# Summing the last two exponentials of each attention group on TensorE instead of VectorE, with a reordered step table

## The chip, the cores and the metric

The kernel runs on the 8 cores of one Trainium2 chip, four cores to a die. Every core runs the same program on its own 256 of the 2 x 1024 rows, and no core talks to another. The metric is device microseconds of the slowest core, from the start of the execution to its end.

## The reference

Two branches read the same normalised input and are multiplied at the end: a multi-query attention over all 1024 rows of a batch (called global below), and two layers of local attention with a feed-forward part. In short:

```
xn = layernorm(x)                                   # [2, 1024, 128]
# global branch: 8 heads of 64, one shared key and value head
q = l2norm((layernorm(xn) * g) @ Wq) ; k, v = split((layernorm(xn) * g) @ Wkv)
attn = softmax(16 * q @ k.T)                        # per head, 1024 keys
s = layernorm(concat_heads(attn @ v) @ Wout) * out_g
# local branch, twice: attention in windows of 64 rows, then a gated feed-forward part
x1 = y + local_attention(rotary(l2norm(q), l2norm(k)), v) @ wo
y  = x1 + (a * gelu(g)) @ w2,  a, g = split(layernorm(shift(x1)) @ w1)
out = x + s * silu(y)
```

The change is in the softmax of the global branch: the sum over 1024 keys that divides `exp(scores) @ v`.

## The kernel before

**One table sets all orders.** SCHEDULE is a list of steps such as `ascores.12`. Each of the five engines walks the same list and runs the part of a step that is its own, so the table sets the program order on every engine. Between engines there are only semaphore waits written at each step. There is no planner at run time: what stands first in an engine's program blocks what stands behind it.

**The global branch.** A core owns two tiles of 128 rows (OWN = 2) and works in micro-steps of 4 heads x 128 rows = 512 columns (MICRO) against one tile of 128 keys. Eight key tiles (SLOTS = 8) make a group, and there are four groups: 32 micro-steps numbered 0 to 31, group u being 8u to 8u + 7. For micro-step m:

- `ascores.m` (L1018): two f16 matmuls into one of two PSUM buffers psS. It needs the exponential of m - 2 to be done.
- `aexp.m` (L621, ScalarE): the exponential into slot m % 8 of the ring p32. It waits until the old contents, those of m - 8, are used up.
- `avalues.m` (L1034): two matmuls with 64 stationary columns each, the exponentials times the values, accumulated over the group in the left half of psV.
- `add.m`: the running sum of exponentials for the denominator. GpSimd adds slots 0 to 5 into pool_sum (L549, five additions a group).

In groups 0 to 2, VectorE adds slots 6 and 7 (L800) into dve_sum, and `join.u` (L805) adds pool_sum to it. Then `sums.u` (L1049) multiplies dve_sum by a matrix of ones, which adds up the 128 key rows: two matmuls, one for each half of psV's rows. In the last group there is no join: `sums.3` multiplies pool_sum, slot 6 and slot 7 by the ones one after the other, six matmuls. `divide.u` (L811, L812, VectorE) takes the reciprocal and scales. `alinear` and `ystats` follow after every second group.

**The local branch** runs between these steps: `project` and `projectv` (L1094, L1110), rotary on VectorE and GpSimd (`cosine`, `sine`, `rotate`, `norm`), `T` (L1121, transposes), `scores` (L1132 to L1142), `exp` (L671, ScalarE), `probs` (L1147), `values` (L1161), `output` (L1172), then the feed-forward part `shift`, `mstats`, `mroot`, `mnorm`, `turnh`, `copyh`, `up`, `gelu`, `gate`, `down`, `store`. `fill` (L1010) are matmuls on zeros without any use of their result. The end of the kernel is the last feed-forward part together with `sums.3`, `divide.3`, `alinear.1`, `ystats.1`, `ynorm.1`, `ogain`, `otanh` and `oput`.

In the profile a f32 matmul shows as two MATMUL records, so an `avalues` step has four records and `sums.0` four; a f16 matmul shows as one. The profile drops buffer numbers from names: p is p32, gT, x, h and so on likewise.

Of the kernel before, what the change touches and what calls it, by code (L numbers as in the profile page):

```python
# [9 lines left out]
SLOTS = 8  # L10
# [3 lines left out]
    xstats.0 xroot.0 xnorm.0 scale.0 scalecopy.0 turnx.0 early.0 lanes.0 project.0 xstats.1 project.1 fill.2  # L14
    fill.1 projectv.0 raw.0 square.0 square.1 raw.1 table.0 xroot.1 sine.0 lengths.0 root.0 cosine.0 lengths.1
    xnorm.1 rotate.0 cosine.1 turnx.1 scale.1 norm.0 lanes.1 sine.1 root.1 acopy.0 early.1 keep.0 expready.0
    T.0 project.2 rotate.1 xstats.2 norm.1 table.1 xroot.2 projectv.1 copyqk.0 acopy.1 scalecopy.1 q.0
    square.2 raw.2 T.1 qsq.0 copyqk.1 project.3 lengths.2 root.2 bound.0 cosine.2 scores.0 square.3 raw.3
    xnorm.2 aturn.2 acopy.2 kv.0 sine.2 sine.3 lengths.3 cosine.3 maximum.0 maximum.1 qlen.0 exp.0 keep.1
    fill.3 exp.1 rotate.2 norm.2 project.4 ksq.0 vcopy.0 weights.0 weights.1 qroot.0 root.3 rotate.3 qunit.0  # L20
    klen.0 norm.3 square.4 probs.0 probs.1 copyprobs.0 copyprobs.1 raw.4 values.0 values.1 take.0 T.2 take.1
    T.3 qhigh.0 copyqk.2 copyqk.3 project.5 qlow.0 lengths.4 kroot.0 kunit.0 raw.5 qT.0 qTcopy.0 scores.1
    square.5 khigh.0 fill.4 output.0 q.1 table.2 cosine.4 table.3 sine.4 root.4 maximum.2 maximum.3 klow.0
    residual.0 lengths.5 root.5 sine.5 exp.2 exp.3 kT.0 weights.2 weights.3 qsq.1 kTcopy.0 cosine.5 qlen.1
    rotate.4 rotate.5 norm.4 norm.5 projectv.2 probs.2 probs.3 copyprobs.2 copyprobs.3 values.2 values.3
    keep.2 take.2 take.3 ascores.0 fill.1 output.1 kTcopy.1 ascores.1 aexp.0 aexp.1 ascores.2 aexp.2 qroot.1
    table.4 residual.1 qunit.1 shift.0 mstats.0 mroot.0 qhigh.1 qlow.1 mnorm.0 ascores.3 ascores.4 aexp.3
    aexp.4 T.4 ascores.5 ascores.6 copyqk.4 expready.1 aexp.5 aexp.6 T.5 turnh.0 qT.1 ascores.7 copyh.0 up.0
    gelu.0 nroot.0 add.1 add.2 kvals.0 add.3 add.4 add.5 copyqk.5 up.1 gelu.1 qTcopy.1 ascores.8 gate.0 gate.1
    up.2 gelu.2 gate.2 scores.2 down.0 maximum.4 maximum.5 store.0 avalues.0 avalues.1 avalues.2 turnx.2  # L30
    aexp.7 exp.4 aexp.8 ascores.9 ascores.10 early.2 lanes.2 exp.5 weights.4 weights.5 project.6 probs.4
    project.7 raw.6 sine.6 square.6 lengths.6 root.6 probs.5 avalues.3 avalues.4 avalues.5 avalues.6 aexp.9
    raw.7 square.7 copyprobs.4 values.4 copyprobs.5 take.4 aexp.10 values.5 avalues.7 take.5 cosine.6 add.7
    join.0 sums.0 rotate.6 norm.6 ascores.11 T.6 aexp.11 copyqk.6 project.8 ascores.12 square.8 aexp.12
    ascores.13 aexp.13 add.9 sine.7 add.10 add.11 output.2 raw.8 sine.8 ascores.14 aexp.14 rowscores.0
    lengths.7 divide.0 lengths.8 residual.2 rowmax.0 cosine.7 ascores.15 ascores.16 projectv.3 rowexp.0
    expready.2 aexp.15 rowweights.0 root.7 root.8 ascores.17 add.12 add.13 rowturn.0 avalues.8 avalues.9
    avalues.10 avalues.11 avalues.12 aexp.16 keep.3 rowcopy.0 rowvalues.0 ascores.18 aexp.17 aexp.18 rowtake.0
    rotate.7 cosine.8 rotate.8 add.15 norm.7 norm.8 T.7 ascores.19 shift.1 mstats.1 ascores.20 rowoutput.0
    join.1 avalues.13 avalues.14 avalues.15 sums.1 mroot.1 mnorm.1 rowresidual.0 divide.1 aexp.19 aexp.20  # L40
    copyqk.7 ascores.21 turnh.1 copyh.1 aexp.21 projectv.4 ascores.22 T.8 up.3 alinear.0 gelu.3 geluready.0
    geluready.1 geluready.2 copyqk.8 keep.4 gate.3 up.4 up.5 gelu.4 gelu.5 ystats.0 gate.4 gate.5 scores.3
    maximum.6 aexp.22 down.1 store.1 ascores.23 ascores.24 turnx.3 exp.6 avalues.16 avalues.17 early.3
    maximum.7 lanes.3 exp.7 table.5 add.17 add.18 add.19 add.20 yroot.0 add.21 weights.6 ynorm.0 weights.7
    project.9 project.10 probs.6 projectv.5 raw.9 square.9 aexp.23 raw.10 probs.7 copyprobs.6 ascores.25
    keep.5 aexp.24 square.10 copyprobs.7 values.6 avalues.18 avalues.19 avalues.20 avalues.21 avalues.22
    sine.9 cosine.9 lengths.9 root.9 sine.10 add.23 rotate.9 join.2 lengths.10 root.10 cosine.10 rotate.10
    norm.9 norm.10 avalues.23 values.7 sums.2 ascores.26 take.6 aexp.25 ascores.27 take.7 aexp.26 aexp.27
    output.4 residual.4 T.9 T.10 ascores.28 ascores.29 shift.2 divide.2 mstats.2 copyqk.9 copyqk.10 scores.4
    aexp.28 aexp.29 ascores.30 aexp.30 maximum.8 maximum.9 add.25 add.26 add.27 mroot.2 add.28 mnorm.2 add.29  # L50
    avalues.24 avalues.25 avalues.26 avalues.27 avalues.28 ascores.31 turnh.2 avalues.29 exp.8 exp.9 weights.8
    weights.9 copyh.2 probs.8 up.6 gelu.6 up.7 gelu.7 probs.9 copyprobs.8 copyprobs.9 gate.6 up.8 gelu.8
    gate.7 gate.8 values.8 values.9 down.2 store.2 ogain.0 take.8 take.9 output.5 avalues.30 residual.5
    shift.3 mstats.3 mroot.3 mnorm.3 aexp.31 avalues.31 sums.3 divide.3 turnh.3 otanh.0 copyh.3 up.9 up.10
    up.11 gelu.9 gelu.10 gelu.11 alinear.1 gate.9 gate.10 gate.11 ystats.1 down.3 yroot.1 oput.0 ynorm.1
    store.3 ogain.1 geluready.3 otanh.1 oput.1
# [7 lines left out]
def gated_mqa_local_block(nc, x, consts_in, masks_in, identh_in, rope_in, scales_in, vec_in, wq, wkv, wout, wqkv, wo, w1, w2, out):  # L64
# [14 lines left out]
    P = 128  # L79
# [19 lines left out]
    OWN = 2  # L99
# [11 lines left out]
    RING = 8  # L111
    POOL_SLOTS = 6
    DVE_ADDS = SLOTS - POOL_SLOTS - 1
# [10 lines left out]
    with ExitStack() as ctx:  # L124
        def sb(name, shape, dt=f32):
            return ctx.enter_context(nc.sbuf_tensor(name, shape, dt))

        def sem(name):
            return ctx.enter_context(nc.semaphore(name))
# [58 lines left out]
        dve_sum = sb("dve_sum", [P, MICRO])  # L188
# [98 lines left out]
        a_dve_added = sem("a_dve_added")  # L287
        a_joined = sem("a_joined")
# [114 lines left out]

        def dve_adds(m):

            return m // SLOTS * DVE_ADDS + max(m % SLOTS - POOL_SLOTS, 1)

# [69 lines left out]
        def _(pool):  # L477
# [17 lines left out]
            def do(kind, u):  # L495
# [69 lines left out]
        def _(act):  # L565
# [4 lines left out]
            def do(kind, u):  # L570
# [151 lines left out]
        def _(dve):  # L722
# [15 lines left out]
            def do(kind, u):  # L738
# [211 lines left out]
        def _(pe):  # L950
# [8 lines left out]
            def do(kind, u):  # L959
# [405 lines left out]
```

## Time and profile before

| what | value |
|---|---|
| median of 3 runs | 125.66 us (125.55 to 126.69) |
| profiled execution, slowest core | 125.53 us |
| its span from first to last instruction | 123.7 us (core 1) |
| spans of the eight cores | 121.5 to 123.7 us |
| busy: TensorE, ScalarE, VectorE, GpSimd | 92%, 73%, 70%, 64% |

The profile is one execution, seen on its slowest core, core 1. Around the span lie 125.53 - 123.7 = 1.8 us of start and end. Busy shares are averages over the whole span; the sections below look at stretches of it.

### The profile page before, as it was taken

The numbers are of one execution on the slowest core, as the hardware profiler recorded it, in microseconds if no ns is written. First come the engines' busy times: TensorE is split into PE (matmuls) and PEld (weight loads), VectorE is DVE, ScalarE is ACT, GpSimd is POOL, SyncE is SP. The second block draws the span as 40 slices with busy tenths as digits, with TensorE's granted clock in tenths as the row PEclk, the third lists the DMA queues.
The fourth block names the chain that finished last, engine by engine and source line by source line (L and its number), as shares of the span: only waits on it lengthen the run. The fifth ranks groups of instructions, "written<-read, shape, count | busy, mean of one in ns | idle before, by whom it ended". The sixth has DMA issues, their size and how long they took to land.

```text
span 123.7 us, 2923 instructions; the slowest of 8 cores (121.5 to 123.7 us)
## 1 busy us (share of the span) xinstructions
PE 113.6 (92%) x982; PEld 71.3 (58%) x982; DVE 87.0 (70%) x206; ACT 90.3 (73%) x243; POOL 79.8 (64%) x89
## 2 busy tenths in 40 slices
PE   6979999798999998999999999999999999899750
PEld 2333254566766765684566467586467765696630
DVE  0432999999888983365899694867798687424882
ACT  4033479799999998999968655399995569983710
POOL 5224996896988919992699996997089977001010
PEclk9999999999999999999999999999999999999998
DMA  4699999612000110000000003003001000000000
GB/s 63 181 220 272 329 280 281 201 32 56 0 5 3 42 43 0 5 0 0 0 5 0 3 0 90 3 0 90 0 0 42 0 5 0 0 8 0 0 20 22
DMA packets 4994, 7.12 MB, mean 58 GB/s; under 512 B 690, under 2 KB 2866, under 8 KB 4980
## 3 DMA queue, kind: packets, MB, share of 16 engines
q1 hardware_dynamic: 4980, 6.94, 21.0%
q8 instruction: 8, 0.13, 0.4%
q14 instruction: 6, 0.05, 0.1%
HBM read 5.37 MB, written 0.13 MB: 44 GB/s over the span
## 4 chain that ended last, share of the span: by engine, by line
PE 66%; ACT 18%; issue 8%; DVE 4%; POOL 1%; POOLq 0%; ACTq 0%; DVEq 0%
PE psS L1018 10%; PE psV L1034 9%; ACT pr L671 6%; PE psX L1240 4%; PE psX L1094 4%; PE psS L956 4%; PE psY L1161 3%; PE psZ L1110 3%; PE psZ L1172 3%; PE psY L1141 3%; PE psX L1250 3%; PE psY L1121 3%; PE psX L1090 2%; PE psY L1147 2%; POOL frs L514 1%
## 5 line engine op out<-in xcount | busy, mean ns | idle before, releaser
L621 ACT ACTIVATE p<-psS 128x512 f32<-128x512 f32 x32 | 18.7, 608 | 6.4 <-PE psS L1018 4.4
L557 POOL TENSOR_TENSOR rot<-raw,table 128x256 f32<-128x256 f32 x22 | 16.0, 750 | 8.8 <-ACT raw L630 8.8
L549 POOL TENSOR_TENSOR pool_sum<-pool_sum,p 128x512 f32<-128x512 f32 x16 | 20.3, 1269 | 1.6
L514 POOL TENSOR_TENSOR rn<-ss,neg_half 128x8 f32<-128x8 f32 x11 | 18.4, 1674 | 1.5 <-DVE ss L849 1.5
L1018 PE MATMUL psS<-qT,kT 128*128 128x512 f16 x64 | 17.9, 380 | 0.1
L1034 PE MATMUL psV<-p,a_values 128*64 128x256 f32 x128 | 16.1, 386 | 0.0
L671 ACT ACTIVATE pr<-psY,less 128x128 f32<-128x128 f32 x40 | 14.1, 382 | 0.0
L514 POOL TENSOR_TENSOR frs<-f_var,neg_half 128x1 f32<-128x1 f32 (+1 forms) x4 | 3.1, 784 | 13.1 <-DVE f_var L910 13.1
L1034 PEld LDWEIGHTS psV<-p,a_values 128*64 128x64 f32 x128 | 8.2, 136 | 4.6 <-issue 1.0
L927 DVE SCALAR_TENSOR_TENSOR gT<-psX,vec,gT 128x128 f32<-128x128 f32 (+3 forms) x11 | 4.0, 384 | 8.0 <-ACT gT L711 8.0
L849 DVE TENSOR_REDUCE ss<-sq 128x8 f32<-128x512 f32 x11 | 7.5, 681 | 2.8 <-ACT sq L635 2.7
L1018 PEld LDWEIGHTS psS<-qT,kT 128*128 128x128 f16 x64 | 5.2, 99 | 6.6 <-issue 5.0
L671 ACT ACTIVATION_READ_ACCUMULATOR pr<-psY,less 128x1 f32 x40 | 8.9, 222 | 0.0
L630 ACT ACTIVATE raw<-psX 128x512 f32<-128x512 f32 x11 | 6.7, 610 | 2.6 <-PE psX L1092 2.4
L1240 PE MATMUL psX<-h2T,w_sb 128*128 128x128 f32 (+3 forms) x44 | 7.5, 308 | 1.1 <-ACT h2T L702 0.5
L1094 PE MATMUL psX<-wqkv_sb,hT 128*128 128x512 f32 x16 | 8.2, 604 | 0.2 <-DVE rqk L865 0.2
L858 DVE TENSOR_TENSOR psX<-psX,rot 128x512 f32<-128x512 f32 x11 | 7.5, 693 | 0.7 <-POOL rot L557 0.6
L854 DVE TENSOR_TENSOR psX<-psX,table 128x512 f32<-128x512 f32 x11 | 7.6, 691 | 0.3 <-ACT sq L635 0.2
L865 DVE SCALAR_TENSOR_TENSOR rqk<-rn,psX 128x512 f32<-128x512 f32 x11 | 7.3, 683 | 0.4 <-POOL rn L514 0.2
L870 DVE TENSOR_REDUCE less<-psY 128x4 f32<-128x512 f32 x10 | 6.5, 685 | 1.4 <-PE psY L1142 1.4
L1240 PEld LDWEIGHTS psX<-h2T,w_sb 128*128 128x128 f32 (+1 forms) x44 | 5.8, 181 | 2.5 <-issue 1.2
L635 ACT ACTIVATE sq<-psX 128x512 f32<-128x512 f32 x11 | 6.7, 613 | 0.7 <-PE psX L1092 0.6
(188 smaller groups left out, 290.0 us busy)
## 6 DMA issues: line engine op xcount, KB each, us to landing
v_mix<-v_own SPq DMA_DIRECT2D x11, 128.0 KB, 2.3
wqkv_sb<-in_wqkv SPq DMA_DIRECT2D x3, 256.0 KB, 5.8
wqkv_sb<-in_wqkv SPq DMA_DIRECT2D x1, 768.0 KB, 10.6
w_sb<-in_w SPq DMA_DIRECT2D x1, 682.0 KB, 8.5
wo_sb<-in_wo SPq DMA_DIRECT2D x2, 256.0 KB, 9.4
w_sb<-in_w SPq DMA_DIRECT2D x1, 384.0 KB, 8.6
x_in<-in_x SPq DMA_DIRECT2D x2, 128.0 KB, 3.2
rope<-in_rope SPq DMA_DIRECT2D x2, 128.0 KB, 5.5
```

The source lines that it names most:

```text
L514: pool.tensor_tensor(dst, src, neg_half[:, 0:src.shape[1]], ALU.pow).then_inc(roots_done, 1)
L549: pool.tensor_tensor(pool_sum[:, :], before_it, p32[:, u % RING, :], ALU.add).then_inc(a_pool_added, 1)
L557: final = pool.tensor_tensor(dst[:, :, :, a:a + hd], src[:, :, :, c:c + hd], sines[:, :, :, a:a + hd], ALU.mult)
L621: act.activation(p32[:, u % RING, :], psS[:, u % 2, :], ACT.Exp, scale=ATT_SCALE).then_inc(a_exps, 1)
L671: final = act.activation(pr[:, u % 2, cols], psY[:, u % 2, cols], ACT.Exp, bias=less[:, u % 2, h:h + 1], accum_out=weight_sum[:, u % 2, h: ...
L849: DVE.tensor_reduce(ss[:, u % 2, :], heads(sq[:, u % 2, :]), AX.X, ALU.add).then_inc(roots_asked, 1)
L854: DVE.tensor_tensor(halves(psX, u), halves(psX, u), turns_of(u, 0), ALU.mult).then_inc(f_cosines, 1)
L858: DVE.tensor_tensor(psX[:, u % 2, :], psX[:, u % 2, :], rot[:, u % 2, :], ALU.add).then_inc(f_rotated, 1)
L1018: final = PE.matmul(psS[:, u % 2, :], kT16[:, t, part, :], qT16[:, j, g * GROUP:(g + 1) * GROUP, :], start=(part == 0), stop=(part == 1))
L1034: final = PE.matmul(psV[r * HALF:(r + 1) * HALF, 0:MICRO // 2], a_values[:, t, :], pair_halves(p32[:, u % RING, :], r), start=(t == 0), st ...
L1094: final = PE.matmul(dst, rows(0, P), w[:, s, :, :], **one)
L1240: final = PE.matmul(up_at(c, g)[0:rows, k * n * P:(k + 1) * n * P], w1_sb[:, l, at:at + rows], h2T[:, 0:n * P], **one)
```

## The change

`add` for slots 6 and 7 and `join` are removed in groups 0 to 2 (six VectorE instructions), with their two semaphores and dve_sum. `sums.u` has one form for all groups, that of the last group before: pool_sum, slot 6 and slot 7 are each multiplied by the ones, six matmuls. Two waits change: the first GpSimd addition of a group waits for the `sums` of the group before instead of its `join`, and an exponential that overwrites slot 6 or 7 waits for `sums` instead of the VectorE addition. The step table is written in another order throughout; the steps in it are otherwise the same.

```diff
 SCHEDULE = [(step.split(".")[0], int(step.split(".")[1])) for step in """
-    xstats.0 xroot.0 xnorm.0 scale.0 scalecopy.0 turnx.0 early.0 lanes.0 project.0 xstats.1 project.1 fill.2
+    xstats.0 xroot.0 xnorm.0 scale.0 turnx.0 lanes.0 early.0 project.0 fill.2 scalecopy.0 raw.0 square.0
...
                     if u % SLOTS == 1:
-                        need(pool, a_joined, u // SLOTS)
+                        need(pool, a_sums, u // SLOTS)
                         before_it = p32[:, (u - 1) % RING, :]
...
                         if old % SLOTS < POOL_SLOTS:
                             act.wait_ge(a_pool_added, pool_adds(old))
                         else:
-                            act.wait_ge(a_dve_added, dve_adds(old))
+                            act.wait_ge(a_sums, old // SLOTS + 1)
...
-                elif kind == "add" and u % SLOTS > POOL_SLOTS:
-
-                    dve.wait_ge(a_exps, u + 1)
-                    if u % SLOTS == POOL_SLOTS + 1:
-                        need(dve, a_sums, u // SLOTS)
-                        before_it = p32[:, (u - 1) % RING, :]
-                    else:
-                        dve.wait_ge(a_dve_added, dve_adds(u) - 1)
-                        before_it = dve_sum[:, :]
-                    DVE.tensor_tensor(dve_sum[:, :], before_it, p32[:, u % RING, :], ALU.add).then_inc(a_dve_added, 1)
-                elif kind == "join":
-
-                    dve.wait_ge(a_dve_added, (u + 1) * DVE_ADDS)
-                    dve.wait_ge(a_pool_added, (u + 1) * (POOL_SLOTS - 1))
-                    DVE.tensor_tensor(dve_sum[:, :], dve_sum[:, :], pool_sum[:, :], ALU.add).then_inc(a_joined, 1)
...
                 elif kind == "sums":
 
-                    parts = [dve_sum[:, :]]
-                    if u < OWN * HEAD_GROUPS - 1:
-                        pe.wait_ge(a_joined, u + 1)
-                    else:
-                        pe.wait_ge(a_pool_added, (u + 1) * (POOL_SLOTS - 1))
-                        pe.wait_ge(a_exps, (u + 1) * SLOTS)
-                        parts = [pool_sum[:, :]] + [p32[:, m % RING, :] for m in range(u * SLOTS + POOL_SLOTS,
-                                                                                     (u + 1) * SLOTS)]
+                    pe.wait_ge(a_pool_added, (u + 1) * (POOL_SLOTS - 1))
+                    pe.wait_ge(a_exps, (u + 1) * SLOTS)
+                    parts = [pool_sum[:, :]] + [p32[:, m % RING, :] for m in range(u * SLOTS + POOL_SLOTS,
+                                                                                 (u + 1) * SLOTS)]
```

The order moves at three places that the prediction speaks of. On TensorE, around `sums.0`, the rows before are these (psV from p and a_values is `avalues`, psY from prT is `values`, psY from pr is `probs`):

```order
L1147 MATMUL psY<-consts,pr 128x128 x4
L1034 MATMUL psV<-p,a_values 64x256 x8
L1161 MATMUL psY<-prT,v_mix 64x64 x2
...
L1034 MATMUL psV<-p,a_values 64x256 x2
L1049 MATMUL psV<-dve_sum,ones 64x256 x2
L1018 MATMUL psS<-qT,kT 128x512 x2
```

And in the changed kernel:

```order
L1120 MATMUL psY<-consts,pr 128x128 x4
L1011 MATMUL psV<-p,a_values 64x256 x8
L1022 MATMUL psV<-pool_sum,ones 64x256 x2
L1022 MATMUL psV<-p,ones 64x256 x4
L1134 MATMUL psY<-prT,v_mix 64x64 x2
...
L995 MATMUL psS<-qT,kT 128x512 x2
```

`sums.0` grows from two matmuls to six and stands ahead of `values.4` instead of behind `values.5`; `sums.1` and `sums.2` grow in the same way.

On ScalarE, in the first third of the program, the rows around the last `acopy` (aT) and the first local exponentials (pr) before are these; v_own is `keep.1`, k_sq is `ksq.0`:

```order
L630 ACTIVATE raw<-psX 128x512
L585 ACTIVATE aT<-psS,vec 128x512
L671 ACTIVATE pr,weight_sum<-psY,less 128x128 x4
L642 ACTIVATE v_own<-psZ 128x512
L671 ACTIVATE pr,weight_sum<-psY,less 128x128 x4
L589 ACTIVATE k_sq<-psS 128x512
```

And in the changed kernel:

```order
L622 ACTIVATE raw<-psX 128x512
L634 ACTIVATE v_own<-psZ 128x512
L577 ACTIVATE aT<-psS,vec 128x512
L663 ACTIVATE pr,weight_sum<-psY,less 128x128 x8
L581 ACTIVATE k_sq<-psS 128x512
```

`keep.1` stands ahead of `acopy.2` instead of between the two local exponentials.

On ScalarE at the end of the program, before (oT is `take`, p is `aexp`, e_tanh is `otanh`, h2T is `copyh.3`):

```order
L682 ACTIVATE oT<-psY 128x256 x2
L621 ACT_TABLE_LOAD
L621 ACTIVATE p<-psS 128x512
L716 ACTIVATE e_tanh<-x 128x128
L702 ACTIVATE h2T<-psX,vec 128x128
```

And in the changed kernel:

```order
L674 ACTIVATE oT<-psY 128x256 x2
L613 ACT_TABLE_LOAD
L613 ACTIVATE p<-psS 128x512
L708 ACTIVATE e_tanh<-x 128x128
L613 ACTIVATE p<-psS 128x512
L694 ACTIVATE h2T<-psX,vec 128x128
```

Two exponentials, `aexp.30` and `aexp.31`, stand behind the last load of the exponential's table instead of one; correspondingly `ascores.30` and `ascores.31` stand behind `turnh.2` on TensorE, and 29 instead of 30 `ascores` steps stand ahead of `scores.4`.

## Rows read from the trace of the kernel before

**Rows 1.** Busy time by engine in three stretches, core 1
```profile
40.70:101.60 60.90, 60.37 (x576) 39.56 (x577) 44.40 (x98) 49.01 (x127) 46.75 (x43) 1.00 0.07 17
0.00:40.70 40.70, 36.86 (x262) 20.07 (x262) 29.79 (x73) 28.41 (x81) 29.04 (x43) 1.00 0.54 146
101.60:123.70 22.10, 16.34 (x150) 11.71 (x146) 12.77 (x36) 12.83 (x36) 4.00 (x5) 0.98 0.03 7
```
**Rows 2.** Chain that ended last: start us, us, what, late in the first stretch
```profile
47.15 0.19 issue
47.34 0.83 DVE h L917 x3
...
92.84 2.59 PE psV L1034 x24
95.43 0.47 PE psY L1161 x16
95.90 0.43 PE psV L1049 x4
```
**Rows 3.** Groups of instructions by line: the additions
```profile
L549 POOL TENSOR_TENSOR pool_sum<-pool_sum,p 128x512 f32<-128x512 f32 x16 | 20.3, 1269 | 1.6
L805 DVE TENSOR_TENSOR dve_sum<-dve_sum,pool_sum 128x512 f32<-128x512 f32 x3 | 2.1, 688 | 0.0
L800 DVE TENSOR_TENSOR dve_sum<-p 128x512 f32<-128x512 f32 x3 | 2.0, 681 | 0.0
```
**Rows 4.** Timeline of TensorE at the end: start us, duration us, what
```profile
108.20 0.64 PE L1240 MATMUL psX<-h2T,w_sb 128*85 128x128 f32 x4 [0.54 <-DVE gT L927]
...
113.26 0.60 PE L1049 MATMUL psV<-pool_sum,ones 128*64 128x256 f32 x4
113.69 1.03 PE L1049 MATMUL psV<-p,ones 128*64 128x256 f32 x8
114.85 0.33 PE L1226 MATMUL psX<-consts,h 128*128 128x128 f32 x1
```
**Rows 5.** Chain that ended last: an ascores step, and the avalues steps 8 to 12
```profile
68.33 0.43 PE psS L1018 x2
...
71.73 2.31 PE psV L1034 x20
```
**Rows 6.** Timeline of ScalarE in the first third
```profile
23.66 0.69 ACT L585 ACTIVATE aT<-psS,vec 128x512 f32<-128x512 f32 x1 [0.84 <-PE psS L972]
25.66 0.60 ACT L642 ACTIVATE v_own<-psZ 128x512 f32<-128x512 f32 x1
```
**Rows 7.** Timeline of TensorE and VectorE in the first third
```profile
27.34 1.10 PE L1094 MATMUL psX<-wqkv_sb,hT 128*128 128x512 f32 x2 [0.20 <-DVE rqk L865]
30.65 0.69 DVE L865 SCALAR_TENSOR_TENSOR rqk<-rn,psX 128x512 f32<-128x512 f32 x1
34.67 1.29 DVE L870 TENSOR_REDUCE less<-psY 128x4 f32<-128x512 f32 x2 [0.36 <-PE psY L1142]
```
**Rows 8.** Timeline of ScalarE and VectorE at the end
```profile
111.66 0.60 ACT L621 ACTIVATE p<-psS 128x512 f32<-128x512 f32 x1
112.16 0.30 ACT L716 ACTIVATE e_tanh<-x 128x128 f32<-128x128 f32 x1
114.45 0.34 DVE L917 TENSOR_SCALAR h<-psX,f_stats,frs 128x64 f32<-128x64 f32 x1
114.77 1.76 DVE L811 RECIPROCAL rden<-psV 128x256 f32<-128x256 f32 x1
```
**Rows 9.** Timeline of VectorE and GpSimd around the first two sums
```profile
65.01 1.75 DVE L811 RECIPROCAL rden<-psV 128x256 f32<-128x256 f32 x1
73.38 2.68 POOL L549 TENSOR_TENSOR pool_sum<-pool_sum,p 128x512 f32<-128x512 f32 x2
```
**Rows 10.** Timeline of TensorE, first of core 0, then of core 1
```profile
39.85 0.60 PE L1018 MATMUL psS<-qT,kT 128*128 128x512 f16 x2
41.75 0.61 PE L1018 MATMUL psS<-qT,kT 128*128 128x512 f16 x2
```

More of the change, by code:

```diff
@@ L13 @@
 SCHEDULE = [(step.split(".")[0], int(step.split(".")[1])) for step in """
-    xstats.0 xroot.0 xnorm.0 scale.0 scalecopy.0 turnx.0 early.0 lanes.0 project.0 xstats.1 project.1 fill.2
-    fill.1 projectv.0 raw.0 square.0 square.1 raw.1 table.0 xroot.1 sine.0 lengths.0 root.0 cosine.0 lengths.1
-    xnorm.1 rotate.0 cosine.1 turnx.1 scale.1 norm.0 lanes.1 sine.1 root.1 acopy.0 early.1 keep.0 expready.0
-    T.0 project.2 rotate.1 xstats.2 norm.1 table.1 xroot.2 projectv.1 copyqk.0 acopy.1 scalecopy.1 q.0
@@ L18 @@
[L18 to L56, printed above, removed]
+    xstats.0 xroot.0 xnorm.0 scale.0 turnx.0 lanes.0 early.0 project.0 fill.2 scalecopy.0 raw.0 square.0
+    xstats.1 table.0 xroot.1 fill.1 project.1 raw.1 expready.0 square.1 scale.1 scalecopy.1 sine.0 lengths.0
@@ new lines @@
+    root.0 sine.1 cosine.0 xnorm.1 rotate.0 lengths.1 turnx.1 projectv.0 root.1 acopy.0 early.1 lanes.1 norm.0
+    T.0 project.2 acopy.1 expready.1 keep.0 q.0 raw.2 square.2 qsq.0 copyqk.0 projectv.1 xstats.2 cosine.1
+    rotate.1 norm.1 xroot.2 table.1 lengths.2 root.2 bound.0 T.1 project.3 copyqk.1 xnorm.2 cosine.2 square.3
+    raw.3 keep.1 scores.0 sine.2 sine.3 lengths.3 cosine.3 maximum.0 maximum.1 qlen.0 rotate.2 norm.2 aturn.2
+    acopy.2 kv.0 fill.3 exp.0 exp.1 weights.0 weights.1 ksq.0 vcopy.0 project.4 qroot.0 root.3 rotate.3
@@ new lines @@
+    qunit.0 klen.0 norm.3 square.4 probs.0 probs.1 copyprobs.0 copyprobs.1 values.0 values.1 raw.4 take.0
+    take.1 T.2 T.3 qhigh.0 copyqk.2 copyqk.3 project.5 table.2 kroot.0 square.5 raw.5 lengths.4 qlow.0 qT.0
+    sine.4 kunit.0 cosine.4 lengths.5 scores.1 khigh.0 qTcopy.0 sine.5 fill.4 output.0 q.1 maximum.2 maximum.3
+    klow.0 residual.0 cosine.5 exp.2 exp.3 weights.2 weights.3 kT.0 qsq.1 kTcopy.0 projectv.2 probs.2 probs.3
+    copyprobs.2 copyprobs.3 values.2 values.3 keep.2 take.2 take.3 fill.1 ascores.0 output.1 kTcopy.1
@@ new lines @@
+    ascores.1 aexp.0 aexp.1 ascores.2 aexp.2 root.4 root.5 rotate.4 qlen.1 norm.4 rotate.5 norm.5 qroot.1
+    residual.1 qunit.1 shift.0 mstats.0 mroot.0 qhigh.1 qlow.1 mnorm.0 ascores.3 ascores.4 T.4 expready.2
+    aexp.3 aexp.4 ascores.5 ascores.6 copyqk.4 aexp.5 aexp.6 T.5 turnh.0 copyh.0 ascores.7 qT.1 up.0 up.1
+    ascores.8 aexp.7 ascores.9 gelu.0 copyqk.5 gelu.1 gate.0 up.2 gelu.2 gate.1 gate.2 qTcopy.1 nroot.0
+    kvals.0 table.3 table.4 add.1 add.2 add.3 add.4 table.5 add.5 scores.2 down.0 avalues.0 avalues.1
@@ new lines @@
+    maximum.4 maximum.5 store.0 turnx.2 lanes.2 avalues.2 avalues.3 aexp.8 early.2 project.6 ascores.10 aexp.9
+    ascores.11 project.7 exp.4 weights.4 probs.4 square.6 raw.6 exp.5 square.7 raw.7 aexp.10 copyprobs.4
+    sine.6 avalues.4 avalues.5 avalues.6 avalues.7 sums.0 values.4 ascores.12 aexp.11 take.4 lengths.6
+    weights.5 probs.5 root.6 lengths.7 cosine.6 rotate.6 norm.6 cosine.7 divide.0 T.6 aexp.12 copyqk.6
+    ascores.13 project.8 square.8 copyprobs.5 ascores.14 rowscores.0 root.7 add.9 add.10 sine.7 lengths.8
@@ new lines @@
+    rowmax.0 raw.8 rowexp.0 rowweights.0 rotate.7 norm.7 avalues.8 values.5 avalues.9 take.5 aexp.13 cosine.8
+    sine.8 root.8 aexp.14 avalues.10 avalues.11 avalues.12 avalues.13 rowturn.0 add.11 add.12 add.13
+    ascores.15 ascores.16 output.2 aexp.15 aexp.16 ascores.17 ascores.18 aexp.17 aexp.18 rowcopy.0 residual.2
+    projectv.3 T.7 ascores.19 ascores.20 rotate.8 norm.8 shift.1 mstats.1 mroot.1 mnorm.1 keep.3 rowvalues.0
+    copyqk.7 aexp.19 rowtake.0 aexp.20 geluready.0 geluready.1 avalues.14 avalues.15 sums.1 rowoutput.0
@@ new lines @@
+    rowresidual.0 divide.1 projectv.4 turnh.1 copyh.1 T.8 ascores.21 up.3 up.4 alinear.0 copyqk.8 gelu.3
+    gate.3 gelu.4 geluready.2 keep.4 geluready.3 up.5 gelu.5 ystats.0 gate.4 gate.5 scores.3 down.1 aexp.21
+    maximum.6 exp.6 ascores.22 ascores.23 store.1 turnx.3 lanes.3 maximum.7 add.17 add.18 add.19 add.20 add.21
+    yroot.0 avalues.16 avalues.17 avalues.18 avalues.19 weights.6 ynorm.0 early.3 aexp.22 exp.7 weights.7
+    project.9 ascores.24 projectv.5 probs.6 project.10 square.9 raw.9 aexp.23 copyprobs.6 keep.5 square.10
@@ new lines @@
+    raw.10 probs.7 ascores.25 copyprobs.7 sine.9 lengths.9 lengths.10 cosine.9 cosine.10 root.9 sine.10
+    root.10 rotate.9 rotate.10 norm.9 norm.10 values.6 avalues.20 avalues.21 avalues.22 avalues.23 values.7
+    sums.2 take.6 aexp.24 take.7 aexp.25 output.4 ascores.26 aexp.26 residual.4 T.9 T.10 ascores.27 ascores.28
+    shift.2 divide.2 mstats.2 copyqk.9 copyqk.10 scores.4 aexp.27 aexp.28 ascores.29 aexp.29 avalues.24
+    avalues.25 avalues.26 avalues.27 maximum.8 maximum.9 mroot.2 mnorm.2 avalues.28 turnh.2 exp.8 exp.9
@@ new lines @@
+    weights.8 weights.9 add.25 add.26 add.27 add.28 add.29 avalues.29 ascores.30 ascores.31 copyh.2 up.6
+    gelu.6 up.7 gelu.7 probs.8 probs.9 copyprobs.8 copyprobs.9 gate.6 gate.7 up.8 gelu.8 gate.8 values.8
+    values.9 take.8 take.9 down.2 output.5 store.2 ogain.0 residual.5 shift.3 mstats.3 mroot.3 mnorm.3 aexp.30
+    otanh.0 aexp.31 avalues.30 avalues.31 sums.3 turnh.3 copyh.3 up.9 up.10 up.11 gelu.9 gelu.10 gelu.11
+    divide.3 alinear.1 oput.0 gate.9 gate.10 ystats.1 gate.11 down.3 yroot.1 ynorm.1 store.3 otanh.1 ogain.1
@@ L57 @@
+    oput.1
 """.split()]
@@ L112, in gated_mqa_local_block @@
     POOL_SLOTS = 6
-    DVE_ADDS = SLOTS - POOL_SLOTS - 1
     FRONT = WINDOW_TILES - OWN
@@ L187, in gated_mqa_local_block @@
         pool_sum = sb("pool_sum", [P, MICRO])
-        dve_sum = sb("dve_sum", [P, MICRO])
         oaT = sb("oaT", [P, PAIRS, P])
@@ L286, in gated_mqa_local_block @@
         a_pool_added = sem("a_pool_added")
-        a_dve_added = sem("a_dve_added")
-        a_joined = sem("a_joined")
         a_sums = sem("a_sums")
@@ L402, in pool_adds @@
             return m // SLOTS * (POOL_SLOTS - 1) + max(m % SLOTS, 1)
-        def dve_adds(m):
-            return m // SLOTS * DVE_ADDS + max(m % SLOTS - POOL_SLOTS, 1)
         def pair_halves(t, r):
```

## Prediction

> **What bounds the kernel now.** I read the stretches first. Between 40.7 and 101.6 us TensorE is busy for 60.37 of 60.90 us, while ScalarE has 49.01, GpSimd 46.75 and VectorE 44.40; ahead of that TensorE is busy for 36.86 of 40.70 us and behind it for 16.34 of 22.10 us [rows 1]. So the kernel has three parts: a first third in which ScalarE and VectorE feed each other, a middle that belongs to TensorE, and a tail in which one feed-forward part and the last division run one step after the other.
>
> Busy time alone doesn't prove the middle. The chain of waits does: there it runs from one TensorE group to the next without a gap. 24 records of `avalues` take 2.59 us from 92.84, the `values` start at 95.43, `sums.2` at 95.90 [rows 2]. The only place where another engine is on it for longer is `mnorm.0`, 0.19 us of issue and 0.83 us of VectorE before the transposes `turnh.0` [rows 2]. 2.59 / 24 is 0.108 us a record, and 0.43 us for the four records of a step; the granted clock of the whole stretch is 1.00, the 2.4 GHz level [rows 1]. None of that is waiting drawn out into busy time.
>
> The Trainium skill ("Perfetto Trace Analysis", Identifying the Most-Contended Engine) says that matmul busy time is not a good measure of the distance to the roofline, and that weight loads should be looked at instead. By it the middle would have room: weight loads fill 39.56 of 60.90 us. The starts of the records decide otherwise here; what the rule would make of the change is rival 3.
>
> **The change part by part.**
>
> *TensorE, more sums.* In groups 0, 1 and 2 each `sums` grows from two matmuls to six, by eight records; 24 records in all, of the same shape as `avalues`. The kernel before shows the six-matmul form already in group 3: four records for pool_sum from 113.26, eight more from 113.69 [rows 4], so 0.43 us a part. By the 24 records of [rows 2] the addition is 2.59 us. All three stand ahead of `scores.4`, so all of it lies in the stretch that TensorE fills. Lower bound: less the 0.53 us that TensorE is idle there, 2.06. Upper bound: full price. I take 2.59, as the one real gap (in front of `turnh.0`) lies ahead of `sums.0` and isn't filled by it.
>
> *VectorE, six instructions gone.* Three of 0.681 and three of 0.688 us [rows 3], 4.1 us in all. VectorE is idle for 16.5 us of the middle [rows 1], and the `sums` started right behind TensorE's own work, without a wait [rows 2]. So I count nothing for it. From above nothing can be lost by it; from below, if VectorE was what fed TensorE somewhere, one addition and one join, 1.37 us.
>
> *TensorE, one step later.* Ahead of `scores.4` stand 29 `ascores` steps instead of 30. One step is 0.43 us [rows 5]. It moves behind `turnh.2`, where TensorE has a gap of 0.54 us in front of the last `up` of that part, waiting for a gate [rows 4]. So the middle is shorter by 0.43 and the tail no longer: -0.43. If the gap is needed by something else it is 0.
>
> *The first third, reordered.* ScalarE waits 0.84 us for the transposes ahead of `acopy.2`, at 22.8 to 23.66, and executes `keep.1` (0.60) two rows later, between the local exponentials [rows 6]. The new order puts `keep.1` into that wait, so the second local softmax ends some 0.5 us earlier (the 0.60 less its overlap with the next instruction). Little of that gets through: the next `project` waits for VectorE's `norm.2` (0.20 us), `T.3` needs `norm.3`, which ends at 31.34, and the next local exponentials need the maxima that start at 34.67, each of them led by a VectorE order that hardly changes here [rows 7]. The fills move ahead of `project.1`, and `turnx.1` ahead of `projectv.0`; worked through step by step with the durations of the trace, `scores.0` then starts some 0.2 us earlier. I take -0.2 on the entry into the middle; bounds -0.9 (all of the wait on `acopy.2`) and +0.5 (the fills delay `project.1`, and with it VectorE's `norm.0` by up to that).
>
> *The tail.* With `aexp.30` and `aexp.31` both behind the table load, and `otanh.0` between, ScalarE goes from 111.66 through 0.50 + 0.30 + 0.50 us [rows 8] and ends `aexp.31` near 113.0. `avalues.31` and the 1.29 us of `sums.3` then end near 114.9 instead of 114.6. Before, `mnorm.3` ended at 114.79 and let both `turnh.3` (114.85 [rows 4]) and the reciprocal (114.77 [rows 8]) start; now the sums are last, by 0.1 to 0.3. The rest of the tail hangs on that reciprocal: +0.2, bounds 0 and +0.5. That `oput.0` and `gate.11` change places on VectorE costs nothing, since `ystats.1` still waits for `alinear.1`.
>
> *The new waits.* GpSimd's first addition of a group and the exponentials of slots 6 and 7 now wait for `sums`. On GpSimd, behind that addition, stand the other four and the `sine` and `root` steps of the local branch; behind the exponentials stand ScalarE's copies for TensorE. `sums.0` comes near 64 us, when GpSimd is still at two `root` steps, and `aexp.14` comes some 6 us later: 0. `sums` itself now waits for GpSimd: the additions of group 1 end at 73.38 + 2.68 = 76.06 [rows 9], two to three us ahead of where TensorE comes to `sums.1`: 0. Tightest is `avalues.8`, which needs `divide.0` and stands ahead of `rowturn` and `output.2` in the new order. Before it started at 71.73 [rows 5] and the reciprocal at 65.01 [rows 9]; now I place `avalues.8` near 68.5 and the end of the division near 67.9. I take 0; see rival 2.
>
> Sum: 2.59 - 0.43 - 0.2 + 0.2 = +2.16 us. The profiled execution took 125.53, of which 123.7 is span and 1.8 lies around it and stays. 125.53 + 2.16 = 127.7. The profiled execution lies 0.13 below the median 125.66, which I leave out. About 1% (1.26 us) is what a measurement can tell from no change here: same reaches from 124.4 to 126.9.
>
> **The rivals.**
>
> 1. *The order pays for the sums.* The first third gives its 0.84 us [rows 6] in full, and the middle's 0.53 us of idle time closes too: 127.7 - (0.84 - 0.2) - 0.53 = 126.5. For it: nearly every step moves. Against it: from `scores.0` on ScalarE is idle for little else than that wait, and VectorE leads.
>
> 2. *A new wait on top.* `avalues.8` waits for `divide.0`, or a `sums` for the last exponential ahead of it. The price is the slip: ScalarE reaches the local exponentials of the third unit some 2 us later against TensorE than before, because `aexp.8`, `early.2` and `aexp.9` now stand ahead of them, and VectorE's `divide.0` stands behind `weights.5`, which needs them. If it slips by 1.4 us instead of my 0.6 us of room, TensorE stands still for 0.8: 128.5. It decides from the point at which `divide.0` ends behind the start of `avalues.8`.
>
> 3. *TensorE is not the bound.* If the weight-load rule above held, the sums would fit beside other work and the removed VectorE instructions would count. At the place where a join counts most that is 1.37 us [rows 3]: 125.53 - 1.4 = 124.1, faster. Against it: the starts of the records in [rows 2].
>
> 4. *The slow cores stop being slow.* Core 1 starts `ascores.0` at 41.75 and core 0 at 39.85 [rows 10], 1.9 us apart, and the time is that of the slowest. If the new order starts all cores like core 0, 127.7 - 1.9 = 125.8, and the sums would not show. Against it: the three runs of before lie at 125.55 to 126.69, so some core was late in each, and nothing in the change touches the transfers or the first matmuls.
>
> **How the numbers follow.** Forecast 0.60 (127.0 to 128.2: 2.16 with the bounds -0.7 and +0.5), rival 1 0.12, rival 2 0.15, rival 3 0.05, rival 4 0.08. The likeliest is 127.7. The range takes rivals 1 and 2 in with their spread and leaves out 3 and 4, 0.13: 126.3 to 128.9. Slower: 0.60 + 0.15 = 0.75. Same: 0.12 + 0.08 = 0.20. Faster: 0.05.
>
> **What the changed profile would show.** Right: `sums.0` to `sums.2` with twelve records each, 0.108 us apart; TensorE still busy for over 99% of the middle, which is some 2.1 us longer; `ascores.0` at 41.4 to 41.8 on the late cores; the reciprocal of `divide.3` started by TensorE, not by `mnorm.3`. Wrong: a middle of about 61 us with gaps elsewhere closed (rival 1), TensorE waiting for the division's multiplication or for p between 60 and 75 us (rival 2), or eight spans close together (rival 4). The forecast fails if the order frees more than the sums cost in the first third.

## The result, and the profile after

| | before | after |
|---|---|---|
| median of 4 runs each | 126.17 us (125.55 to 126.92) | 129.75 us (128.15 to 129.85) |
| ratio | | 1.0273, 95% interval 1.0219 to 1.0326 |
| profiled execution, its span, slowest core | 125.53, 123.7, core 1 | 129.8, 128.0, core 3 |

Slower, as forecast, but by 3.6 us at the medians and 4.3 us between the profiled executions instead of 2.16. Medians are over all executions; the ratios leave out the few slow ones (such as one of 144.22 us of the kernel with the old first third) and compare with executions of before taken alongside, whose median is 126.08 to 126.20 us. Cores begin the middle at different times in one execution, so I compare cores that start alike. The spans of the first four cores of the changed kernel (the other four take 125.3 to 127.8):

```profile
core 0: 125.5 us, clock 0.978
core 1: 127.8 us, clock 0.993
core 2: 128.0 us, clock 0.995
core 3: 128.0 us, clock 0.994
```

For every kernel below I take three lengths on one core that started early: up to the first `values.2`, from there to `scores.4` (the middle), and from `scores.4` to the end of the span. The middle is the same on all cores of a kernel to 0.14 us, and the end to 0.2, except in the two kernels below in which the clock fell. This window of after is the middle on core 0 (length, then busy us and instruction count of TensorE, its weight loads, VectorE, ScalarE, GpSimd, then clock and transfers):

```profile
38.86:101.80 62.94, 61.82 (x561) 40.61 (x562) 39.35 (x88) 48.31 (x126) 42.38 (x39) 1.00 0.07 16
```

And the same stretch of before, on its core 0:

```profile
38.75:98.48 59.73, 59.15 (x540) 38.65 (x541) 43.55 (x94) 48.55 (x127) 46.12 (x42) 1.00 0.07 17
```

The middle is 3.21 us longer, not 2.16, and TensorE is idle for 1.12 us of it instead of 0.58. The sums are what was forecast. On the chain of waits of after, `sums.0` is 12 records of 0.108 us (the four of `sums.2` in [rows 2] took 0.43):

```profile
63.00 1.88 PE psV L1011 x16
64.88 1.29 PE psV L1022 x12
```

The largest idle stretch of TensorE in the middle is new. On the timeline (start, us, engine, line, what, idle time before and its releaser) of TensorE, core 3, it stands ahead of `project.6`:

```profile
56.61 1.08 PE L1011 MATMUL psV<-p,a_values 128*64 128x256 f32 x8
...
57.99 1.08 PE L1011 MATMUL psV<-p,a_values 128*64 128x256 f32 x8
59.60 0.63 PE L1057 MATMUL psX<-wqkv_sb,hT 128*32 128x512 f32 x3 [0.52 <-issue]
```

ScalarE at the same place, same core:

```profile
54.34 1.01 ACT L602 ACTIVATE qT<-psV 128x1024 f16<-128x1024 f16 x1
57.34 1.28 ACT L613 ACT_TABLE_LOAD   x1 [1.99 <-issue]
58.64 0.60 ACT L613 ACTIVATE p<-psS 128x512 f32<-128x512 f32 x1
59.13 0.37 ACT L618 ACTIVATE hT<-psX 64x256 f32<-64x256 f32 x1
```

ScalarE stands still for 1.99 us and only then loads the exponential's table for `aexp.8`; `early.2`, which `project.6` needs, comes behind both. `aexp.8` overwrites slot 0 of p32, so it waits for `avalues.0`, the first four records at 56.61. In the old order `aexp.7` came first there, whose slot was empty. ScalarE of before, core 0: the load starts at once, `aexp.7` follows it, and `aexp.8` comes four local exponentials later, without a wait:

```profile
51.39 1.28 ACT L621 ACT_TABLE_LOAD   x1
52.68 0.60 ACT L621 ACTIVATE p<-psS 128x512 f32<-128x512 f32 x1
...
54.54 0.61 ACT L621 ACTIVATE p<-psS 128x512 f32<-128x512 f32 x1
```

At the end, TensorE and then VectorE, core 3 (against [rows 4] and [rows 8]):

```profile
116.01 0.43 PE L1189 MATMUL psX<-x,consts 128*128 128x64 f32 x2 [0.45 <-DVE x L860]
116.28 0.39 PE L1194 MATMUL psX<-x,consts 128*128 128x64 f32 x2
116.60 1.08 PE L1011 MATMUL psV<-p,a_values 128*64 128x256 f32 x8
117.51 0.60 PE L1022 MATMUL psV<-pool_sum,ones 128*64 128x256 f32 x4
```
```profile
119.02 1.76 DVE L788 RECIPROCAL rden<-psV 128x256 f32<-128x256 f32 x1 [0.42 <-PE psV L1022]
```

The reciprocal now waits for TensorE, 0.42 us. Both last `avalues` steps stand behind the statistics' matmuls (L1189, L1194), and TensorE is idle for 0.45 us ahead of those. Before, `avalues.30` ran there, core 1:

```profile
111.61 0.65 PE L1034 MATMUL psV<-p,a_values 128*64 128x256 f32 x4
...
112.19 0.43 PE L1216 MATMUL psX<-x,consts 128*128 128x64 f32 x2
```

### The profile page after: what moved, and what is told of

It is laid out like the page before. It is cut to its first block, busy times and chain, and to the rows that moved or that the text cites. A ratio compares the mean times of both kernels' runs of the same rounds, so it can differ in the third digit from the quotient of the medians.

```text
span 128.0 us, 2963 instructions; the slowest of 8 cores (125.3 to 128.0 us)
## 1 busy us (share of the span) xinstructions
PE 117.1 (92%) x1006; PEld 73.4 (57%) x1006; DVE 83.4 (65%) x200; ACT 90.7 (71%) x243; POOL 79.3 (62%) x89
## 4 chain that ended last, share of the span: by engine, by line
PE 58%; issue 7%; ACT 7%; DVE 4%; POOL 1%; POOLq 0%; DVEq 0%; ACTq 0%
PE psV L1011 11%; PE psS L995 10%; PE psX L1213 4%; PE psX L1067 4%; PE psY L1134 3%; PE psV L1022 3%; PE psZ L1145 3%; PE psY L1094 3%; PE psX L1223 3%; PE psZ L1083 2%; ACT pr L663 2%; PE psY L1120 2%; PE psY L1114 2%; POOL frs L506 1%; ACT raw L622 1%
## 5 line engine op out<-in xcount | busy, mean ns | idle before, releaser
L541 POOL TENSOR_TENSOR pool_sum<-pool_sum,p 128x512 f32<-128x512 f32 x16 | 21.0, 1313 | 3.5 <-ACT p L613 1.6
L549 POOL TENSOR_TENSOR rot<-raw,table 128x256 f32<-128x256 f32 x22 | 15.5, 727 | 7.7 <-ACT raw L622 7.4
L854 DVE TENSOR_TENSOR pr<-pr,weight_sum 128x512 f32<-128x512 f32 x10 | 7.2, 720 | 0.3
## 6 DMA issues: line engine op xcount, KB each, us to landing
v_mix<-v_own SPq DMA_DIRECT2D x11, 128.0 KB, 2.3
x_in<-in_x SPq DMA_DIRECT2D x2, 128.0 KB, 3.8
rope<-in_rope SPq DMA_DIRECT2D x2, 128.0 KB, 6.1
```

The costliest lines, as they stand in the source:

```text
L541: pool.tensor_tensor(pool_sum[:, :], before_it, p32[:, u % RING, :], ALU.add).then_inc(a_pool_added, 1)
L549: final = pool.tensor_tensor(dst[:, :, :, a:a + hd], src[:, :, :, c:c + hd], sines[:, :, :, a:a + hd], ALU.mult)
```

## The experiments

Theory A: the sums cost their records, 2.59 us, and the rest of the loss is the order. Theory B: the sums cost more than their records, and the order nothing. The table gives, from the starts of `values.2` and `scores.4` and the span, the three lengths on one early core; each kernel's section has its median and ratio.

| kernel | first third | middle | end | span |
|---|---|---|---|---|
| before | 38.75 | 59.73 | 23.3 | 121.8 |
| after | 38.86 | 62.94 | 23.7 | 125.5 |
| sums alone | 39.13 | 62.33 | 23.3 | 124.8 |
| order alone | 38.84 | 61.97 | 23.7 | 124.5 |
| after, one part | 38.80 | 61.23 | 23.7 | 123.7 |
| after, first third of before | 38.68 | 62.92 | 23.7 | 125.3 |
| after, table load moved | 38.73 | 62.03 | 23.7 | 124.5 |
| before, one step later | 38.33 | 59.31 | 23.8 | 121.4 |
| the same, otanh.0 last | 38.51 | 59.31 | 23.7 | 121.5 |
| before, filled start | 38.31 | 59.73 | 23.4 | 121.4 |
| best version | 38.27 | 59.30 | 23.7 | 121.3 |

**Sums alone.**

The code of after, in the order of before without its six steps:

```diff
-    take.5 cosine.6 add.7
-    join.0 sums.0 rotate.6
+    take.5 cosine.6 sums.0 rotate.6
...
```

> The changed code with the order of before: only the sums move to TensorE, nothing else changes place. Theory A (the sums cost their records, the rest of the loss is the order): the middle grows by 24 records of 0.108 us, 2.59 us, nothing waits for ScalarE ahead of project.6, and the first third and the tail stay as in the kernel before; 125.7 + 2.6 = 128.3 us. Theory B (the sums cost more than their records, because they stand in the way of others, and the order is worth nothing): 129.2 to 129.8 us, nearly all of the changed kernel's time.

128.74 us, ratio 1.0202 (1.0160 to 1.0245). The middle on core 1:

```profile
39.13:101.46 62.33, 61.79 (x565) 40.39 (x566) 40.46 (x88) 48.59 (x127) 45.61 (x42) 1.00 0.07 16
```

2.60 us longer than before, against 24 x 0.108 = 2.59, and the idle time of TensorE is 0.54 (0.58 before). VectorE is busy for 3.09 us less, and nothing of that comes back. Theory A, and the term of the forecast, hold to 0.01 us.

**Order alone.**

The code of before, in the order of after with six steps added where VectorE is idle in after:

```diff
-    turnx.2 lanes.2 avalues.2
+    turnx.2 lanes.2 add.7 join.0 avalues.2
-    rotate.8 norm.8 shift.1
+    rotate.8 norm.8 add.15 join.1 shift.1
-    sine.9 lengths.9 lengths.10
+    sine.9 lengths.9 add.23 join.2 lengths.10
```

> The code of before (slots 6 and 7 added by VectorE) in the changed order, with the additions and joins put into VectorE's idle places. Theory A: the new order alone costs 0.7 in the first third, about 1.0 in the middle and nothing net at the end (0.43 less ahead of scores.4, 0.43 more behind the last sums): 125.7 + 1.3 to 1.8 = 127.0 to 127.5 us. Theory B: 125.5 to 126.1 us.

128.87 us, ratio 1.0215 (1.0180 to 1.0251): the order costs as much as the sums, well over what I expected. The middle is 2.24 us longer, the end 0.4. So the two prices don't add: 2.60 + 2.24 is 4.84, and together they cost 3.21, 1.63 less. Theory B is gone, and A was incomplete.

**After, with one part of the sums.** (Slots 6 and 7 are left out of the sums of groups 0 to 2.)

```diff
+                    parts = parts if u == OWN * HEAD_GROUPS - 1 else parts[:1]
                     for i, part in enumerate(parts):
```

> The changed kernel, but in groups 0, 1 and 2 the sums take GpSimd's part alone (slots 6 and 7 are left out of those denominators): 24 records fewer on TensorE, all orders and waits the same. Theory A: 2.59 us less than the changed kernel, 129.75 - 2.6 = 127.15 us, still slower than before by what the order costs. Theory B: 126.2 us or less.

128.19 us, ratio 1.0182 (1.0134 to 1.0230). Without 24 records the middle is 1.71 us shorter than in after, not 2.59. TensorE's timeline shows where the other 0.88 went, core 6, behind `sums.0`:

```profile
62.18 0.60 PE L1019 MATMUL psV<-pool_sum,ones 128*64 128x256 f32 x4
63.14 0.34 PE L1131 MATMUL psY<-prT,v_mix 128*64 128x64 f32 x4 [0.36 <-ACT prT L665]
...
65.01 0.66 PE L1091 MATMUL psY<-consts,rqk 128*128 128x128 f32 x4 [0.20 <-DVE rqk L838]
```

`values.4` now waits for ScalarE's copy and `T.6` for VectorE. In after neither wait is there; yet `T.6` starts 26.21 us behind `values.2` here and 26.20 in after. So all that `sums.0` saves is lost at this place, while `sums.1` and `sums.2` gave 0.86 and 0.75. In the new order ScalarE and VectorE are late here, and in the changed kernel the longer `sums.0` covers the lateness. That is 0.88 of the 1.63 by which the prices don't add. The other 0.74 is what VectorE's six instructions cost in the new order (order alone 61.97, this kernel 61.23, with as many records on TensorE); it shows on TensorE only behind the second and the third join.

**After, with the first third of before.**

All steps that after has ahead of `ascores.0`:

```diff
-    xstats.0 xroot.0 xnorm.0 scale.0 turnx.0 lanes.0 early.0 project.0 fill.2 scalecopy.0 raw.0 square.0
+    xstats.0 xroot.0 xnorm.0 scale.0 scalecopy.0 turnx.0 early.0 lanes.0 project.0 xstats.1 project.1 fill.2
...
```

> The changed kernel with the steps ahead of ascores.0 in the order of before. Theory A: values.2 starts near 40.65 on a late core as in before instead of 41.33, the middle and the tail keep their lengths, 129.75 - 0.7 = 129.05 us. Rival: something later (the four steps of the middle that wait for VectorE and ScalarE) takes the time back, 129.6 to 129.8 us.

129.57 us, ratio 1.0272 (1.0231 to 1.0313). My expectation failed. `values.2` begins at 38.38 to 41.45 on the eight cores, in after at 38.66 to 41.43, in before at 38.46 to 40.65. From `scores.0` to `values.2` it is 18.94 us here, 18.98 in after and 18.94 in before, each on its early core. So the order of the first third is worth 0.1 us, and the 0.68 us by which the slowest profiled core of after began later is the spread between cores, which the kernel with the old first third has too.

**After, with the table load in the wait.**

```diff
-    ascores.4 T.4 expready.2 aexp.3
+    ascores.4 T.4 aexp.3
-    gate.1 gate.2 qTcopy.1 nroot.0
+    gate.1 gate.2 qTcopy.1 expready.2 nroot.0
```

> The changed kernel with one instruction moved: the dummy exponential that stood behind T.4, where its table was loaded already, now stands behind the last copy ahead of aexp.8, so that the table load lies in the wait of aexp.8 for avalues.0 and not behind it. Theory (the slot-0 wait of aexp.8 with the load behind it makes early.2 late, and that is TensorE's 0.52 us ahead of project.6): the gap goes, and values.2 to scores.4 shrinks from 62.94 to 62.3 to 62.45 us on every core; 129.75 - 0.55 = 129.2 us. Rival (the 0.52 us is only where a later wait shows first): the gap goes, but probs.4, values.4 or T.6 wait as long, 62.85 to 62.95 us.

128.91 us, ratio 1.0226 (1.0192 to 1.0260). ScalarE on core 1:

```profile
52.77 1.28 ACT L684 ACT_TABLE_LOAD   x1
54.06 0.20 ACT L684 ACTIVATE warm_exp<-warm 128x1 f32<-128x1 bf16 x1
54.76 0.60 ACT L609 ACTIVATE p<-psS 128x512 f32<-128x512 f32 x1 [0.49 <-issue]
55.50 0.38 ACT L614 ACTIVATE hT<-psX 64x256 f32<-64x256 f32 x1
```

Its TensorE, same core:

```profile
54.01 1.08 PE L1007 MATMUL psV<-p,a_values 128*64 128x256 f32 x8
...
56.41 0.63 PE L1053 MATMUL psX<-wqkv_sb,hT 128*32 128x512 f32 x3
```

The load lies in the wait and `aexp.8` starts 0.75 us after the start of `avalues.0`; in the changed kernel it was the load that started 0.73 us after it (57.34 against 56.61). So the wait for slot 0 was not the cost: it is still there, and the load behind it is what came too late. The 0.52 us ahead of `project.6` are gone, and the middle falls to 62.03: 0.91 us, more than that gap. Compared from start to start, what stands ahead of `project.6` is 0.58 us shorter and what stands behind it 0.33, in pieces of at most 0.09 us at `probs`, `T` and `projectv`. I take these for smaller waits of the same late ScalarE, as one moved instruction removes them all; no row names ScalarE for each. Of the 0.91, 0.63 was idle time of TensorE (1.12 to 0.49) and 0.28 was counted as busy (61.82 to 61.54), so the busy share hides a part of such waiting. Against the sums alone the order now saves 0.30 in the middle, which is the step that is taken out of it (0.43) less 0.13 that I can't place.

**Before, with one step later.** The first try also moved a dummy Gelu.

The kernel before with the order of after from `scores.4` on. More moves than the expectation below says: `avalues.30` goes behind the statistics' matmuls, for one, and `divide.3` behind the last `up`.

```diff
-    T.9 T.10 ascores.28 ascores.29 shift.2
+    T.9 T.10 ascores.28 shift.2
...
-    scores.4 aexp.28 aexp.29 ascores.30 aexp.30
+    scores.4 aexp.27 aexp.28 ascores.29 aexp.29
...
-    output.5 avalues.30 residual.5 shift.3 mstats.3 mroot.3 mnorm.3 aexp.31 avalues.31 sums.3
+    output.5 store.2 ogain.0 residual.5 shift.3 mstats.3 mroot.3
+    mnorm.3 aexp.30 otanh.0 aexp.31 avalues.30 avalues.31 sums.3
```

> The kernel before with the changed order from scores.4 on: ascores.29 moves behind it, aexp.30 behind the table load, nothing else changes. My prediction's terms: -0.43 ahead of scores.4 and +0.2 behind it, 126.0 us. Theory now: the step that is taken out of the middle makes ScalarE wait for ascores.29, so aexp.30 no longer fits ahead of the local exponentials and ends the sums later: values.2 to scores.4 59.73 to 59.30, scores.4 to the end 23.33 to 23.70, sum -0.05 us, 126.15 us.

129.69 us, ratio 1.0280 (1.0240 to 1.0320). My slip: `geluready.3` had come ahead of `scores.4`. ScalarE on core 1, and the wait on TensorE that followed:

```profile
98.27 1.28 ACT L691 ACT_TABLE_LOAD   x1
99.56 0.20 ACT L691 ACTIVATE warm_exp<-warm 128x1 f32<-128x1 bf16 x1
99.77 1.28 ACT L618 ACT_TABLE_LOAD   x1
101.06 1.08 ACT L618 ACTIVATE p<-psS 128x512 f32<-128x512 f32 x2
```
```profile
101.81 0.59 PE L1015 MATMUL psS<-qT,kT 128*128 128x512 f16 x2 [2.19 <-ACT p L618]
```

One dummy instruction of 0.2 us in the wrong place costs two table loads and 2.19 us of TensorE. A second kernel had the slip too:

> As the run with one step later on the kernel before, and otanh.0 behind aexp.31 on ScalarE instead of ahead of it. Theory (aexp.31 ends the last sums, and those the reciprocal): the last exponential and the reciprocal come 0.2 us earlier than there, scores.4 to the end 23.5, 59.3 + 23.5 against 59.73 + 23.33 of before, -0.26 us, 125.95 us. Rival (mnorm.3 or something else holds the reciprocal): no better than that run.

129.56 us, 1.0278 (1.0236 to 1.0321); it tells nothing of `otanh.0`. Both again, with `geluready.3` where it stood before:

> The run with one step later again, without its slip: there a dummy Gelu (geluready.3) had also come ahead of scores.4, and its two table loads of 1.28 us held ScalarE and with it TensorE for 2.19 us. Now geluready.3 stands at the end as in the kernel before. Theory: values.2 to scores.4 59.73 to 59.30, scores.4 to the end 23.33 to 23.70, net -0.05 us, 126.05 us. My prediction's terms: -0.43 + 0.2, 125.9 us, with the end at 23.53.

126.05 us, ratio 0.9994 (0.9974 to 1.0015). In the mean of the eight cores the middle is shorter by 0.43 and the end longer by 0.38: no gain, as the theory had it. For the cause the next kernel is needed.

```diff
-    mnorm.3 aexp.30 otanh.0 aexp.31 avalues.30 avalues.31 sums.3
+    mnorm.3 aexp.30 aexp.31 otanh.0 avalues.30 avalues.31 sums.3
```

> As that, with otanh.0 behind aexp.31. Theory: scores.4 to the end 23.50 instead of 23.70, the middle the same, 125.85 us. Rival (mnorm.3 holds the reciprocal): 23.70.

126.16 us, ratio 0.9996 (0.9972 to 1.0020). The rival was right that it changes nothing, though `mnorm.3` isn't the reason. ScalarE and then TensorE, core 1:

```profile
109.09 1.09 ACT L617 ACTIVATE p<-psS 128x512 f32<-128x512 f32 x2
```
```profile
109.56 0.44 PE L1212 MATMUL psX<-x,consts 128*128 128x64 f32 x2 [0.45 <-DVE x L879]
109.83 0.39 PE L1217 MATMUL psX<-x,consts 128*128 128x64 f32 x2
110.15 1.08 PE L1030 MATMUL psV<-p,a_values 128*64 128x256 f32 x8
111.06 0.60 PE L1045 MATMUL psV<-pool_sum,ones 128*64 128x256 f32 x4
```

From 109.56 on TensorE works without a pause. Not the last exponential ends the sums, but TensorE's own row. `avalues.30`, 0.43 us, lost its place in the 0.45 us gap and now lies on the path; that fits the 0.38, though no kernel put it back alone. The step is taken out of the full stretch and put into another one that is full.

**Before, with a filled start.** An attempt at the other thing that sets the time, the late cores.

```diff
-    project.0 xstats.1
+    fill.2 project.0 xstats.1
```

> The kernel before with two more filling matmuls ahead of project.0, where TensorE is idle for 0.78 us on cores that then run at the 1.2 GHz level until 14 to 19 us. Theory (that idle time is what lets the clock fall, and the late cores are the ones on which it stays low): all cores start values.2 at 38.4 to 38.9 us and the time is 123.7 to 124.2 us. Rival (the wait for the weights' transfer behind it decides): the spread of 38.5 to 42 us stays and the time is 125.7 to 127 us.

125.49 us, ratio 0.9956 (0.9932 to 0.9980). Less than the theory said: the cores of the profiled execution start `values.2` at 38.31 to 40.52, in before at 38.46 to 40.65. The spans and granted clocks of all executions in the ratio tell which lateness went. In those of before, 47 of 136 cores have a mean granted clock of 0.973 or less, and such a core is the slowest in 14 of 17 executions. With the filled start none of 88 cores is below 0.984. The other late cores stayed: 32 of the 88 take 123.1 us or more. On one of them, core 6 of the profile (`values.2` at 40.44), the gap is filled, but its matmuls are slower than those of core 2 already ahead of it (1.05 us at 6.57 against 0.59 at 6.16). Why, no run here shows. So the theory holds for one kind of late core and not for the other.

**The best version** has this and the two edits at the end (the order of after from `scores.4` on, and `otanh.0` behind `aexp.31`):

> As that, with two filling matmuls ahead of project.0: the version that should beat both kernels. The two gains add up: 125.49 measured with the filling matmuls alone, less 0.25, so 125.2 us; the fastest cores at 121.2 us of span.

125.64 us, ratio 0.9975 (0.9958 to 0.9992). Seven of its eight cores lie between 121.2 and 122.0, one is late:

```profile
core 5: 123.4 us, clock 0.986
core 6: 121.2 us, clock 0.998
```

So both versions with the filled start are faster than the changed kernel, and a little faster than the one before (0.44% and 0.25%, intervals just below 1, less than the 1% that I had counted as telling). The edits at the end add nothing: 125.64 against the 125.2 that I expected.

## Why the prediction was wrong

- *TensorE, more sums*: +2.59 forecast, +2.60 measured. Right. The weight-load rule of the Trainium skill ("Perfetto Trace Analysis", Identifying the Most-Contended Engine) would have left room for them; here weight loads fill 38.65 of 59.73 us and the sums cost their full price. Rival 3 is out.
- *VectorE, six instructions gone*: 0 forecast; 3.09 us less busy, none of it in the time. Right in the old order. In the new one VectorE is tighter: with the additions in it the middle was 0.74 us longer (61.97 against 61.23), in the places that I gave them.
- *One step later*: -0.43 forecast for the middle, -0.43 measured.
- *The first third*: -0.2 forecast, +0.1 measured. `keep.1` did go into the wait and nothing came of it.
- *The tail*: +0.2 forecast, +0.41 measured (23.31 to 23.72, means of eight cores). The sign and the place (the reciprocal waits for the sums) were right, the mechanism wasn't: I counted `aexp.31`, and TensorE's own row decides. One step later and the tail cancel, -0.43 + 0.41; that the moved step costs nothing behind `scores.4` was wrong.
- ***The new waits*: 0 forecast, +1.04 measured** (62.94 - 62.33 + 0.43), of which the table experiment undoes 0.91; the other 0.13 stay open. This is the step that failed. I looked at the waits that the change writes and not at those that the order turns on: the wait of `aexp.8` for slot 0 of the ring was in the code of before and never late there. In the new order it stands ahead of a table load of 1.28 us, and `early.2` and TensorE's `project.6` come behind that load. Rival 2 had half of the cause, ScalarE too late for the third unit, because `aexp.8`, `early.2` and `aexp.9` stand ahead; it looked for it at `avalues.8`, some eleven microseconds too far on, where TensorE does not wait, and did not have the load. The sign that I named, TensorE busy for over 99% of the middle, came out at 98.2% (61.82 of 62.94).

Sum on early cores: 2.60 - 0.43 + 0.1 + 0.41 + 1.04 = 3.72, against 125.5 - 121.8 = 3.7 of span. That is 1.56 over my 2.16: 1.04 by the waits, 0.3 by the first third, 0.2 by the tail. What is left to the 4.3 of the profiled executions is the later start of the slowest core, and that differs between executions: the profiled one of before, from which I counted, was among its fastest (125.53, median 126.17). Rival 4 had asked the right question with the wrong sign.

## What to carry to other kernels

When a table of steps is rewritten, go through every wait that was never late before, above all those on ring slots, and ask which producer now stands behind it; here an automatic table load went behind the wait of the instruction that needed it, and a dummy instruction ahead of the wait hid it (0.91 us). A step taken out of a full stretch is a gain only if it lands in a gap that nothing else used. Price the operation and the order in kernels of their own: their costs needn't add, since one can cover the other's waits.

## What the runs showed of the hardware

- The load for `aexp.8` took 1.28 us and the exponential started 0.02 us behind its end (57.34 + 1.28, 58.64). The Trainium skill ("ScalarE: Activation LUTs", What ACT_TABLE_LOAD costs) adds a drain of about 1.38 us to each switch; the rows show none behind the load, and the two loads of the slip follow each other in 1.50 us with an instruction between them.
- After the same pause of TensorE (2.2 us) the clock fell on some cores and not on others: from `scores.4` to the end cores 3, 4 and 5 of the slip took 27.0 to 27.3 us, the other five 26.1 to 26.2. The slip's core 3, then its core 1 (columns as above):

```profile
102.00:104.00 2.00, 0.00 (x0) 0.00 (x0) 2.00 (x4) 1.98 (x4) 1.83 (x3) 1.00 0.00 0
104.00:106.00 2.00, 1.95 (x10) 0.99 (x12) 0.10 (x1) 1.72 (x7) 1.86 (x2) 0.65 0.00 0
106.00:108.00 2.00, 2.00 (x12) 1.09 (x10) 1.25 (x2) 2.00 (x12) 1.86 (x2) 0.50 0.00 0
```
```profile
102.00:104.00 2.00, 2.00 (x18) 1.17 (x18) 0.00 (x0) 1.71 (x9) 1.86 (x2) 1.00 0.00 0
```

At 0.50, the 1.2 GHz level, core 3 lost another 1.24 us against core 1 by `sums.3` (16.87 us behind the start of `scores.4`, core 1 15.63), so a long wait can cost half as much again behind it.
